# Spare-row copies on SyncE, later weight pieces in two row tiles, and an earlier split of the gate's weights, in a fused graph layer and mixture of experts

## The edit

SyncE instead of GpSimd issues the eight copies of the blank block, after the two first weight pieces and ahead of its loop over row tiles. ScalarE's second piece in row tiles 2 and 3 is scaled and split one group later than before (the first piece keeps its groups). In row tile 2 GpSimd takes the remainders of rows 0 and 1 between the two weight subtractions instead of after both. VectorE splits the gate's weights after row tile 0's statistics, in group 0, instead of in group 2.

```diff
+        UNITS = ((0, 2), (1, 3))
+        UNITS_AT = {2: ((1, 4), (2, 5)), 3: ((0, 3), (1, 4))}
...
                 start_row(3, HALF, N, adj_ld[1])
                 unit(1, 1)
+                sp.wait_ge(const_set, 3)
+                for c in range(TILES - LEAST):
+                    sp.dma_start(x_rows[SPARE + c * S:SPARE + (c + 1) * S, :].rearrange("(h p) w -> p h w", p=P),
+                                 padrow[:, :, :]).then_inc(spare_st, 16)
+                sp.dma_start(out[NP:NP + S, :].rearrange("(h p) d -> p h d", p=P),
+                             padrow[:, :, 0:D]).then_inc(spare_st, 16)
                 pairs(sp, body)
...
-                            late = 1 if third else 0
-                            if weights and g - late in (0, 2):
-                                scaled(r - 1, 2 * s + (g - late) // 2)
-                            if weights and g - late in (1, 3):
-                                split(r - 1, 2 * s + (g - late) // 2)
+                            scale_at, split_at = UNITS_AT.get(i, UNITS) if isinstance(i, int) else UNITS
+                            if weights and g in scale_at:
+                                scaled(r - 1, 2 * s + scale_at.index(g))
+                            if weights and g in split_at:
+                                split(r - 1, 2 * s + split_at.index(g))
...
-                pool.wait_ge(const_set, 3)
-                for c in range(TILES - LEAST):
-                    pool.dma_start(x_rows[SPARE + c * S:SPARE + (c + 1) * S, :].rearrange("(h p) w -> p h w", p=P),
-                                   padrow[:, :, :]).then_inc(spare_st, 16)
-                pool.dma_start(out[NP:NP + S, :].rearrange("(h p) d -> p h d", p=P),
-                               padrow[:, :, 0:D]).then_inc(spare_st, 16)
...
                         i = 2 * r + s
+                        third = isinstance(i, int) and i == 2
                         for u in ((2 * s, 2 * s + 1) if weights else ()):
+                            if third and u == 1:
+                                rest_of_row(0, 0)
+                                rest_of_row(1, 1)
...
-                        if isinstance(i, int) and i == 2:
-                            rest_of_row(0, 0)
-                            rest_of_row(1, 1)
+                        if third:
                             dispatch(0, 0)
...
                             if third and g == 0:
                                 residual(0, 0, 0)
                                 statistics(0, 0)
+                                split_gate()
...
-                            if third and g == 2:
-                                split_gate()
```

## The computation

```python
x = x + adj @ (layernorm(x) * W)
n = layernorm(x)
scores = n @ Wg + bg
top, idx = top_k(scores, 2)
weight = softmax(top)
h = relu(n @ W1[e] + b1[e])
y = h @ W2[e] + b2[e]
out = x + sum_over_top2(weight * y)
```

## The kernel as it stood

| what | value |
|---|---|
| median of 3 runs | 655.58 us (655.21 to 658.32) |
| profiled execution, time / span | 658.31 us / 656.6 us |
| TensorE busy (matmul) | 621.4 us, 95% of the span |
| VectorE / ScalarE / GpSimd busy | 464.2 / 310.1 / 288.2 us |
| share of the chain that ended last, on TensorE | 86% |
| mean granted TensorE clock | 0.989 |
| loads of weight pieces, SyncE | 32 of 512 KB, median 4.4 us to landing |
| loads of adjacency rows, SyncE | 21 of 1663.5 KB, median 8.8 us to landing |
| copies of spare rows, GpSimd | 7 of 260 KB, median 4.5 us to landing |

### One profiled run, no edit

How to read it: one execution, slowest core, us unless ns; L and a number is a source line. 1 busy time by engine, 2 the same in 40 slices (tenths; PEclk the granted TensorE clock), 3 DMA queues, 4 the chain that set the end, 5 groups by cost and what they waited for, 6 DMA issues and landing times.

```text
span 656.6 us, 18949 instructions
## 1 busy us (share of the span) xinstructions
PE 621.4 (95%) x5366; PEld 513.1 (78%) x5367; DVE 464.2 (71%) x1295; ACT 310.1 (47%) x562; POOL 288.2 (44%) x301
## 2 busy tenths in 40 slices
PE   1997999999999999999999999999999999999894
PEld 1786999999999999999976767777777777776672
DVE  4968667676676766768778878676677676776771
ACT  3865777677676744334332434333243333433331
POOL 3675655665556633122133234434344443344433
PEclk9997999999999999999999999999999999999997
DMA  8767778787887856556226565434345344354432
GB/s 280 275 236 264 253 252 317 263 307 261 271 293 252 287 206 211 189 166 218 71 65 120 142 83 81 68 52 78 54 69 80 56 64 65 56 83 72 67 48 32
DMA packets 84637, 103.55 MB, mean 158 GB/s; under 512 B 46141, under 2 KB 76411, under 8 KB 81659
## 3 DMA queue, kind: packets, MB, share of 16 engines
q1 hardware_dynamic: 72266, 84.72, 43.0%
q0 software_dynamic: 12064, 17.18, 14.4%
q10 hardware_dynamic: 272, 1.20, 0.6%
HBM read 74.36 MB, written 22.71 MB: 148 GB/s over the span
## 4 chain that ended last, share of the span: by engine, by line
PE 86%; DVE 8%; issue 2%; DMA 2%; POOL 0%; DVEq 0%; ACT 0%; SPq 0%; POOLq 0%
PE acc L1191 32%; PE tp L1301 22%; PE acc L1316 14%; PE tp L1174 11%; PE acc L1318 7%; DMA w2s<-in_x_dram 1%; DVE wst L899 1%; DVE adjT L921 1%; PE small L1203 1%; DVE adj_in L1083 1%; DVE w2s L915 1%; DVE hid L1090 1%; DVE xn L1016 1%; PE small L1213 1%; DMA out_dram<-adj_in,zi 1%
## 5 line engine op out<-in xcount | busy, mean ns | idle before, releaser
L1191 PE MATMUL acc<-hid,adjT 128*128 128x256 f16 x2028 | 249.8, 274 | 0.3 <-POOL hid L655 0.3
L1191 PEld LDWEIGHTS acc<-hid,adjT 128*128 128x128 f16 x2028 | 195.8, 98 | 23.0 <-issue 0.7
L1301 PE MATMUL tp<-adj_in,w1s 128*128 128x256 f16 (+1 forms) x1488 | 161.7, 265 | 3.6 <-issue 2.0
L1301 PEld LDWEIGHTS tp<-adj_in,w1s 128*128 x1488 | 137.6, 98 | 27.0 <-issue 6.4
L1316 PE MATMUL acc<-w2s,hid 128*128 x456 | 149.9, 379 | 1.6 <-issue 1.1
L752 POOL DMA_INDIRECT out_dram<-adj_in,zi x62 | 98.1, 1582 | 93.1 <-ACT adj_in L608 76.1
L921 DVE SCALAR_TENSOR_TENSOR adjT<-tp,adjT 128x640 f16<-128x640 f32 (+1 forms) x156 | 114.3, 733 | 33.2 <-ACT adjT L520 29.8
L520 ACT ACTIVATE adjT<-tp 128x640 f16<-128x640 f32 (+1 forms) x156 | 98.4, 631 | 69.3 <-PE tp L1174 68.6
L1318 PE MATMUL acc<-w2s,hid 128*128 x456 | 124.3, 273 | 0.0
L1174 PE MATMUL tp<-ident,adj_in 128*128 128x128 f32 x676 | 102.3, 279 | 18.6 <-DMA adj_in<-in_adj_dram 13.7
L594 ACT ACTIVATE hid<-adj_in 128x512 f16<-128x512 f32 x124 | 76.1, 628 | 79.8 <-DVE adj_in L1083 79.6
(11 more groups left out here) (148 smaller groups left out, 432.7 us busy)
## 6 DMA issues: line engine op xcount, KB each, us to landing
adj_in<-in_adj_dram SPq DMA_DIRECT2D x21, 1663.5 KB, 8.8
wst<-in_L_ffn_W_dram SPq DMA_DIRECT2D x32, 512.0 KB, 4.4
adj_in<-in_L_ffn_b_dram SPq DMA_DIRECT2D x31, 128.0 KB, 3.5
out_dram<-xin SPq DMA_DIRECT2D x26, 128.0 KB, 3.5
xin<-in_x_dram SPq DMA_DIRECT2D x25, 128.0 KB
adj_in<-in_adj_dram SPq DMA_DIRECT2D x2, 1023.5 KB, 10.8
x_rows<-w1s POOLq DMA_DIRECT2D x7, 260.0 KB, 4.5
adj_in<-in_adj_dram SPq DMA_DIRECT2D x2, 896.0 KB, 4.5
```

Of the source, the lines that this page charges most:

```text
L1191: last = nc.tensor.matmul(acc[s][:, 0, :], adjT[:, k % NBUF, av, b * P:(b + 1) * P], hid[:, blk, hv, :], start=(blk == 0 and v == 0), stop ...
L1301: last = nc.tensor.matmul(h_ps[c // 2][:, c % 2, slots], w, xT[:, s, xv, k, slots], start=(k == 0 and n == 0), stop=(k == KD - 1 and n == 2))
```

## On the chip

The edit cost 0.52% of the run time.

The changed kernel took 659.77 us (median of 19 runs, 656.82 to 661.27), the kernel before 655.73 us beside it (19 runs, 653.56 to 658.32). The ratio is 1.0052, with a 95% interval of 1.0041 to 1.0063: slower by about 3.4 us (the two medians alone lie 4.04 us apart). Neither the forecast of 650.4 us nor its range up to 654.6 held.

The account below looks back on a forecast made before the run. TensorE was taken to set the time in this stretch. Savings of 3.2, 0.6 and 2.9 us, together 6.7, less about 1.5 us for the late third weight piece, gave net 5.2 us: 650.4 us, range 648.3 to 654.6.

Parts of the forecast that it names:

- The removed waits: Row tile 2: TensorE's two stops for VectorE, 3.21 and 0.98 us, of which 3.2 and 0.6 us were to be saved.
- the long wait: TensorE's 3.21 us stop in row tile 2, from VectorE's 4.20 us normalisation beside GpSimd's subtractions; 3.2 us to be saved.
- the short one: TensorE's 0.98 us stop in row tile 2, behind the gate's 1.65 us scaling beside GpSimd's copy issues; 0.6 us saved.
- The third piece: Third weight piece, behind SyncE's copies, 2 to 3 us late for ScalarE, holding TensorE for about 1.5 us.
- The half clock: TensorE's granted clock of 0.50 and 0.54 for 7 us after row tile 2's 3.21 us stop; 2.9 us saved.
- The strongest way to the other side: SyncE's copies delay piece and adjacency, TensorE waits 5 us or more in row tile 3, clock halves: 659.5 us, chance 0.06.
- Row tile 4's adjacency: Load behind the weight piece in SyncE's queue, delayed by the copies; TensorE would wait 5 us or more in row tile 3.

## Review

### Why the prediction was wrong

The forecast was 650.4 us, 5.2 us faster; the change is slower by about 3.4 us (ratio 1.0052). The main cause: the copies on SyncE delay the third weight piece, and the wait that the change removes in row tile 2 comes back in row tile 3, longer in some executions, and with TensorE's half clock behind it. With the changed kernel edited so that SyncE issues only that piece ahead of its wait for a row store, at 49.27 us instead of 54.54, the loss is gone: 655.99 us against 656.63 of the kernel before on the same chip.

- **The removed waits: right.** TensorE stood still twice in row tile 2, for VectorE, and the forecast took 3.2 us from the long wait and 0.6 us from the short one. They went from 3.21 and 0.98 us to 0.44 us in all, 3.75 us saved. The reading behind it held as well: VectorE's normalisation of 128 x 256 took 4.20 us beside two of GpSimd's weight subtractions, 2.33 us beside one (with the copies back on GpSimd) and 0.41 us beside none. By the Trainium skill, SBUF — State Buffer, "Who interferes with whom", GpSimd and some VectorE forms share a pair of ports that the one that issues first keeps for its whole instruction. The trace agrees: in the kernel before the first subtraction started at 50.21 us and the second ended at 54.4; the normalisation started at 51.01 and ended only at 55.21, behind both and a remainder of 0.67 us that followed them.

- **The third piece: this term was mis-sized.** The forecast had this piece of weights 2 to 3 us late for ScalarE and charged 1.5 us of TensorE's time for it, an estimate with no rows behind it. In two traces of the changed kernel it was 5.21 and 7.13 us late, and TensorE waited 3.44 us, or 5.35 and then 1.40 us. Two delays add up. ScalarE now comes for it at 54.0 us instead of 58.6. With the copies put back on GpSimd, and the piece issued at 52.61 us, ScalarE waited 1.53 us for it, where in the kernel before it did not wait. And SyncE issues the piece behind the load of x rows, which waits for a row store to land, a wait that the forecast did not follow; the store went out behind 5.9 us of copy issues and took 7.1 us instead of 4.6 to release the load. The Trainium skill says that SyncE, ScalarE and GpSimd issue onto the same 16 DMA engines (DMA: Bandwidth & Descriptors, "Issuing engines are not separate DMA queues"). The seven copies took 8.0 us to land from SyncE and 4.5 us from GpSimd a few microseconds later; no run here separates the issuer from what else was in flight.

- **The half clock: counted as a sure saving of 2.9 us, it was neither sure nor saved, and this turned the sum.** TensorE's granted clock had been half for some 7 us behind the long wait. The size was right: two executions of the kernel before with waits of 2.81 and 2.80 us, one with a granted clock of 0.50 (1.2 GHz) behind it and one at 1.00 (2.4 GHz), start row tile 5's first product 2.85 us apart and took 658.48 and 654.97 us. But two of four traces of the kernel before do not have it. The forecast read the half clock in an execution of 658.31 us and took it off a median of 655.58 us, which need not hold the full 2.9 us. Both traces of the changed kernel have it, behind the new wait. In the first of them the waits add up to 3.88 us against 3.96 us in an execution of the kernel before without the half clock, and yet row tile 5's first product starts 3.1 us later: the clock, not the waits. In the second they add up to 7.19 us, which is 3.2 of the 4.8 us by which that product starts later.

- **The strongest way to the other side** was put at 659.5 us with a chance of 0.06: copies in SyncE's queue, a wait of 5 us or more in row tile 3, half clock again. The path was the right one: a late piece, a new wait in row tile 3, 3.44 us in one trace and 5.35 us in the other, and the half clock behind it. The chance was far too small for a path that the same text had already priced in part. That the time came out at 659.77 us, so near to 659.5, is luck: the forecast does not work its price out, and by its own terms 655.58 us, less 3.8 us of removed waits and with 5 us of a new one, is about 656.8 us. Row tile 4's adjacency, also named there, cost nothing in the changed kernel, but it stood right behind the piece: with the piece ahead, TensorE waited 3.05 us for it, and with both ahead, other transfers were late and the kernel took 660.74 us. None of the orders tried here came near the 6.7 us that the forecast saved in this stretch before its charge for the piece. With the copies back on GpSimd and all else changed, ScalarE and TensorE meet the transfers too, and the kernel takes 654.93 us against 656.63, a difference inside its uncertainty (ratio 0.9972 to 1.0008).

- **Which part of the change costs.** By the medians, none alone. Only the copies moved to SyncE gave 656.64 us against 656.69: the piece is just as late, but in the one trace TensorE idles 4.07 us in five parts, none over 1.72 us, at full clock. One of those ten runs still took 661.55 us, with a mean granted clock of 0.990. The rest without the copies' move gave 654.93 us. Together they clear row tile 2 and let TensorE run into the late piece in one wait of 3.44 us or more. That the one long wait instead of five short ones makes the difference is read from these traces; no run changed it alone.

What stays open: how often the clock falls in either kernel. The half clock stands in two of four traces of the kernel before and in both of the changed one, which gives no share. The mean granted clocks of all runs point the same way: 0.9915 on average over 19 runs of the changed kernel, 0.9936 over 49 of the kernel before. The difference of 0.002 would be 1.4 us of 657 us, as an estimate, but these means also cover the last microseconds, in which TensorE is idle and the granted clock differs between traces. The fastest run of the changed kernel, 656.82 us, has 0.997, like the executions of the kernel before without the half clock (0.996 and 0.997), so the changed kernel can probably do without it too. That the new wait draws the half clock more often, and so makes part of the 3.4 us, is argued from this and not shown.

### What to carry to other kernels

Before counting a removed wait as saved, move the whole timeline up by it and ask of each transfer in the next two tiles whether it can still be there: not from the landing time alone but from the moment when its issuing engine gets to it, past every wait in front. An issuing engine that waits for a landing in the middle of its program turns one delayed store into delays of everything behind it, so bulk copies that nobody needs soon should not be put ahead of such a store. And when a saving rests on the clock, look at several executions first; two traces of the same kernel differed here by 3.6 us, about as much as the change moved the median.

### What the runs showed of the hardware that had not been expected

- The granted clock fell behind a wait of 2.81 us in one execution and stayed at 1.00 behind one of 2.80 us in another of the same program. It fell behind waits of 2.81, 3.05, 3.21, 3.44 and 5.35 us, and with the piece and row tile 4's adjacency both issued ahead also behind waits of only 2.13 us (to 0.50) and 1.95 us (to 0.56). Behind 2.80 us in two executions of the kernel before, behind 2.19 us with the copies on GpSimd and the rest changed, and behind 1.72 us with only the copies on SyncE, it stayed at 1.00. So the length of one wait does not decide it in these traces.
- SyncE can be held while issuing: the second row store took 0.43 us to issue in one trace of the changed kernel and 1.60 us in the other, which is 1.2 of the 2.0 us by which the next piece was issued later there (56.52 against 54.54 us).
- Seven copies of 260 KB needed 8.0 us each (the median) to land from SyncE, behind two half rows of adjacency and two weight pieces from the same engine, and 4.5 us from GpSimd, 3.6 us later. Whether the issuer or the other transfers made the difference is not shown.
- A VectorE normalisation of 128 x 256 took 0.41 us alone, 2.33 us beside one GpSimd subtraction and 4.20 us beside two; a VectorE operation on 128 x 1 took 1.73 us beside a subtraction of 2.13 us.
